# Moving the small arithmetic of the layer normalisations from VectorE to GpSimd

### Which function is being tuned?

```python
def _layernorm(x, axis=-1, eps=1e-05):
    m = jnp.mean(x, axis=axis, keepdims=True)
    v = jnp.var(x, axis=axis, keepdims=True)
    return (x - m) / jnp.sqrt(v + eps)
...
    sig = jax.nn.sigmoid(jnp.einsum('bsh,hk->bsk', x, W_ret) + b_ret)
    def ema_step(carry, s_t):
        xi = 0.5 * s_t + 0.5 * carry
        return (xi, xi)
    _, ret = jax.lax.scan(ema_step, ...)
    h = _layernorm(x + retention_output, ln1_scale, ln1_bias)
    ffn = jnp.einsum('bsf,fh->bsh', jax.nn.gelu(jnp.einsum('bsh,hf->bsf', h, W1) + b1), W2) + b2
    out = _layernorm(h + ffn, ln2_scale, ln2_bias)
...
    h = h + attn(_layernorm(h))
    h = h + moe(_layernorm(h))
```

### What was edited?

Only `bn_stats` stays on VectorE. The small instructions run on GpSimd, written anew with operations of two operands or one operand and two constants: 21 in place of 18. Each waits for the one that it reads. The splits that stood between VectorE's small steps now follow the statistics. The copies of `rs` and `nm` into `rz` and `nmz` move to GpSimd too, and the loop over the four middle steps is written out.

```diff
@@ -396,67 +396,62 @@
                     mm.then_inc(summed, 1)
-def ln_stats(V, dve, sem, seen, tiles, st, mv, rstd, nmr, fillers=0, filler=None, between=None):
-    n = len(tiles)
-    left = [fillers]
-    rstd, nmr = rstd[:, 0:n], nmr[:, 0:n]
-    diff, total, sq, var, half = (mv[:, j, 0:n] for j in range(5))
-    mean_e, sq_e, mean_o, sq_o = (st[:, 0:n, j] for j in (1, 2, 4, 5))
+LN_STEPS = 21
+def ln_stats(V, stats, tiles, st, between=None):
     for j, x in enumerate(tiles):
         if j == TB and between:
             between()
-        V.bn_stats(st[:, j, :], x).then_inc(sem, 1)
-    def after_last(k):
-        if left[0]:
-            left[0] -= 1
-            filler()
-        dve.wait_ge(sem, seen + k)
-    after_last(n)
-    V.tensor_tensor(diff, mean_e, mean_o, ALU.subtract).then_inc(sem, 1)
-    V.tensor_tensor(total, mean_e, mean_o, ALU.add).then_inc(sem, 1)
-    V.tensor_tensor(sq, sq_e, sq_o, ALU.add).then_inc(sem, 1)
-    after_last(n + 3)
-    V.scalar_tensor_tensor(out=diff, in0=diff, scalar=0.25, in1=diff, op0=ALU.mult, op1=ALU.mult).then_inc(sem, 1)
-    V.tensor_scalar(sq, sq, 1.0 / D, EPS, ALU.mult, ALU.add).then_inc(sem, 1)
-    k = n + 5
-    after_last(k)
-    V.tensor_tensor(var, sq, diff, ALU.add).then_inc(sem, 1)
-    after_last(k + 1)
-    V.tensor_scalar(half.bitcast(I32), var.bitcast(I32), 1, None, ALU.logical_shift_right).then_inc(sem, 1)
-    after_last(k + 2)
-    V.tensor_scalar(rstd.bitcast(U32), half.bitcast(I32), -1.0, RSQRT_SEED, ALU.mult, ALU.add).then_inc(sem, 1)
-    k += 3
-    for _ in range(3):
-        after_last(k)
-        V.scalar_tensor_tensor(out=half, in0=rstd, scalar=0.5, in1=rstd, op0=ALU.mult, op1=ALU.mult).then_inc(sem, 1)
-        after_last(k + 1)
-        V.tensor_tensor(half, half, var, ALU.mult).then_inc(sem, 1)
-        after_last(k + 2)
-        V.scalar_tensor_tensor(out=rstd, in0=half, scalar=1.5, in1=rstd, op0=ALU.subtract, op1=ALU.mult).then_inc(sem, 1)
-        k += 3
-    after_last(k)
-    V.scalar_tensor_tensor(out=nmr, in0=total, scalar=-0.5, in1=rstd, op0=ALU.mult, op1=ALU.mult).then_inc(sem, 1)
-    assert k + 1 == ln_signals(n) and left[0] == 0
-def ln_signals(n):
-    return n + 18
+        V.bn_stats(st[:, j, :], x).then_inc(stats, 1)
+def ln_chain(G, pool, chain, base, n, st, mv, rstd, nmr):
+    seen = [base]
+    rstd, nmr = rstd[:, 0:n], nmr[:, 0:n]
+    diff, total, sq, var, half, mean = (mv[:, j, 0:n] for j in range(6))
+    mean_e, sq_e, mean_o, sq_o = (st[:, 0:n, j] for j in (1, 2, 4, 5))
+    def link(ins):
+        seen[0] += 1
+        return ins.then_inc(chain, 1)
+    def wait(back=0):
+        pool.wait_ge(chain, seen[0] - back)
+    link(G.tensor_tensor(diff, mean_e, mean_o, ALU.subtract))
+    link(G.tensor_tensor(sq, sq_e, sq_o, ALU.add))
+    link(G.tensor_tensor(total, mean_e, mean_o, ALU.add))
+    wait(1)
+    link(G.tensor_scalar(sq, sq, 4.0 / D, 4.0 * EPS, ALU.mult, ALU.add))
+    link(G.tensor_tensor(diff, diff, diff, ALU.mult))
+    wait()
+    link(G.tensor_tensor(var, sq, diff, ALU.add))
+    link(G.tensor_scalar(mean, total, -0.5, None, ALU.mult))
+    wait(1)
+    link(G.tensor_scalar(rstd.bitcast(U32), var.bitcast(I32), -0.5, RSQRT_SEED, ALU.mult, ALU.add))
+    for last in (False, False, True):
+        wait()
+        link(G.tensor_tensor(half, rstd, rstd, ALU.mult))
+        wait()
+        link(G.tensor_tensor(half, half, var, ALU.mult))
+        wait()
+        link(G.tensor_scalar(half, half, -1.0 if last else -0.5, 3.0 if last else 1.5, ALU.mult, ALU.add))
+        wait()
+        link(G.tensor_tensor(rstd, rstd, half, ALU.mult))
+    wait()
+    link(G.tensor_tensor(nmr, mean, rstd, ALU.mult))
+    assert seen[0] - base == LN_STEPS
 W1_BEFORE_RET, W1_BEFORE_R, W2_BEFORE_H1 = 1, 4, 4
 GELU_BEFORE_TANH, GELU_BEFORE_N2, GELU_BEFORE_X, GELU_BEFORE_COPIES = 1, 2, 3, 5
-SPLITS_AFTER_SCAN, SPLITS_IN_LN = 2, 3
-ONE, TWO = ln_signals(TB), ln_signals(2 * TB)
+SPLITS_AFTER_SCAN = 2
 def attn_phase(nc, io, scratch, per, xs):
@@ -506,7 +501,7 @@
         st = [sb(f"st{j}", [P, 2 * TB, 6]) for j in range(2)]
-        mv = [sb(f"mv{j}", [P, 5, 2 * TB]) for j in range(2)]
+        mv = [sb(f"mv{j}", [P, 6, 2 * TB]) for j in range(2)]
         rs = [sb(f"rs{j}", [P, 2 * TB]) for j in range(2)]
         nm = [sb(f"nm{j}", [P, 2 * TB]) for j in range(2)]
@@ -523,7 +518,8 @@
         next_loaded, sh_high = sem("next_loaded"), sem("sh_high")
         w_high, w_low = sem("w_high"), sem("w_low")
         b_ret_halved, halves_made = sem("b_ret_halved"), sem("halves_made")
-        ln_a, ln_b, stats_kept = sem("ln_a"), sem("ln_b"), sem("stats_kept")
+        stats_a, stats_b, ln_a, ln_b = sem("stats_a"), sem("stats_b"), sem("ln_a"), sem("ln_b")
+        stats_kept = sem("stats_kept")
         x_ready, x_turned, x_copied, x_split = sem("x_ready"), sem("x_turned"), sem("x_copied"), sem("x_split")
         ret_mm, tanh_done, scanned, r_ready = sem("ret_mm"), sem("tanh_done"), sem("scanned"), sem("r_ready")
         r_turned, h1n_ready, h1_turned, h1_copied = sem("r_turned"), sem("h1n_ready"), sem("h1_turned"), sem("h1_copied")
@@ -546,13 +542,8 @@
         def iterations(eng, step):
-            step(0, 0), step(1, 1), step(2, 0)
-            with eng.Fori(0, (B - 4) // 2) as pair:
-                step(pair * 2 + 3, 1)
-                step(pair * 2 + 4, 0)
-            for i in range(B - 1, B + 3):
+            for i in range(B + 3):
                 step(i, i % 2)
         at = lambda i, n: type(i) is int and i == n
...
@@ -607,9 +591,35 @@
                 pool.wait_ge(z_rows, b + 1)
                 scatter(G, xs, ring, rt["slot_in"], b, scat)
+            def chain_b(i, n, kept, scaled):
+                pool.wait_ge(stats_b, all_b(i))
+                if kept:
+                    pool.wait_ge(x_ready, kept)
+                if scaled:
+                    pool.wait_ge(n2_ready, scaled)
+                ln_chain(G, pool, ln_b, chains_b(i - 1) if i >= 0 else 0, n, st[1], mv[1], rs[1], nm[1])
+            def chain_a(i, n, t, h1, z):
+                pool.wait_ge(stats_a, all_a(i))
+                if h1:
+                    pool.wait_ge(h1n_ready, h1)
+                if z:
+                    pool.wait_ge(z_ready, z)
+                    pool.wait_ge(stats_kept, 2 * z)
+                ln_chain(G, pool, ln_a, chains_a(i - 1), n, st[0], mv[0], rs[0], nm[0])
+                if t >= 0:
+                    pool.wait_ge(ln_a, chains_a(i))
+                    G.tensor_copy(slice_of(rz, t), rs[0][:, n - TB:n]).then_inc(stats_kept, 1)
+                    G.tensor_copy(slice_of(nmz, t), nm[0][:, n - TB:n]).then_inc(stats_kept, 1)
             def step(i, q):
                 front, mid, tail, last, more = parts(i)
                 f, m, t = i, i - 1, i - 2
+                if tail or more:
+                    chain_b(i, tiles_b(i), min(i + 1, B), max(i - 2, 0))
+                if front or tail:
+                    chain_a(i, tiles_a(i), t if tail else -1, min(i, B), max(i - 2, 0))
                 if front:
                     pool.wait_ge(x_ready, f + 1)
@@ -622,6 +632,7 @@
                     pool.wait_ge(routed, 1)
                     scatter_rows(0)
+            chain_b(-1, TB, 0, 0)
             iterations(pool, step)
             for b in range(1, SCATTERED_FIRST):
                 scatter_rows(b)
...
@@ -741,18 +752,14 @@
                         tiles += [Ht(t, j) for j in range(TB)]
                         if not front:
                             new_h()
-                    ln_stats(V, dve, ln_a, signals_a(i), tiles, st[0], mv[0], rs[0], nm[0], 
-                             SPLITS_IN_LN if mid and front else 0, splits, new_h if tail and front else None)
+                    if i >= 1:
+                        dve.wait_ge(ln_a, chains_a(i - 1))
+                    ln_stats(V, stats_a, tiles, st[0], new_h if tail and front else None)
                 splits(FB)
                 if more:
                     x_low(f + 1)
                 if mid:
                     residual(m, 1 - q, 0)
-                if tail:
-                    o = TB if front else 0
-                    dve.wait_ge(ln_a, signals_a(i) + (TWO if front else ONE))
-                    V.tensor_copy(slice_of(rz, t), rs[0][:, o:o + TB])
-                    V.tensor_copy(slice_of(nmz, t), nm[0][:, o:o + TB]).then_inc(stats_kept, 1)
                 if front:
                     h1_low(f, q, 0)
                 if front:
...
@@ -834,7 +841,7 @@
                     for k in range(GELU_BEFORE_TANH if front else 0, GELU_BEFORE_N2 if front else FB):
                         gelu_of(m, k, first)
                 if tail:
-                    act.wait_ge(ln_b, signals_b(i) + (TWO if more else ONE))
+                    act.wait_ge(ln_b, chains_b(i))
                     for j in range(TB):
                         a = normalise(n2[:, j, :], tokY[j], 1, j)
                     a.then_inc(n2_ready, 1)
...
```

(24 more changed lines are left out.)

### Where does the old version spend its time?

How to read it: one execution, slowest core, us unless ns; L and a number is a source line. 1 busy time by engine, 2 the same in 40 slices (tenths; PEclk the granted TensorE clock), 3 DMA queues, 4 the chain that set the end, 5 groups by cost and what they waited for, 6 DMA issues and landing times. The chain is left out here.

```text
span 704.8 us, 10666 instructions
## 1 busy us (share of the span) xinstructions
PE 497.0 (71%) x3788; PEld 454.8 (65%) x3788; DVE 492.0 (70%) x1267; ACT 286.2 (41%) x514; POOL 183.9 (26%) x211
## 2 busy tenths in 40 slices
PE   0004053048888898888898156939999999999895
PEld 0004053037877787777786036939999999999895
DVE  7999986386687786876966837524566666647786
ACT  1040221346477665775776435102444444422110
POOL 5869700100000000000000467730000000017774
PEclk9999999999999999999999579979999999999898
DMA  7900202461520110101000132255166666224444
GB/s 264 395 0 2 46 19 45 110 112 41 142 24 0 24 20 4 22 1 21 0 1 1 37 127 95 94 129 133 39 155 154 154 154 154 72 80 119 139 143 127
DMA packets 43010, 59.95 MB, mean 85 GB/s; under 512 B 11864, under 2 KB 37209, under 8 KB 42584
## 3 DMA queue, kind: packets, MB, share of 16 engines
q1 hardware_dynamic: 34728, 43.72, 22.0%
q0 software_dynamic: 7808, 15.67, 9.3%
q10 hardware_dynamic: 432, 0.02, 0.0%
HBM read 32.19 MB, written 27.26 MB: 84 GB/s over the span
## 5 line engine op out<-in xcount | busy, mean ns | idle before, releaser
L392 PE MATMUL psK<-pw_re,l_re 64*32 64x64 f32 x512 | 25.4, 310 | 95.3 <-DVEq L344 95.1
L392 PEld LDWEIGHTS psK<-pw_re,l_re 64*32 64x32 f32 x512 | 22.4, 148 | 96.0 <-DVEq L344 95.6
L1434 ACT ACTIVATE silu_g<-psGU 128x384 f32<-128x384 f32 (+1 forms) x64 | 33.9, 531 | 114.6 <-PE psGU L1504 114.6
L1149 POOL DMA_INDIRECT expert_rows<-ring,slot_in x48 | 53.2, 1109 | 96.4 <-DVEq L719 79.1
L1297 POOL DMA_INDIRECT ring<-expert_out,slot_out x24 | 25.7, 1069 | 172.2 <-DMA expert_out<-y_out 165.2
L1317 DVE TENSOR_TENSOR act_a<-silu_g,psGU 128x384 f32<-128x384 f32 (+1 forms) x64 | 38.5, 601 | 37.2 <-ACT silu_g L1434 37.0
L1502 PE MATMUL psGU<-job_x_hi,sh_w 128*128 128x384 f32 x128 | 47.1, 368 | 17.8 <-DVE act_a L1317 10.9
L618 POOL DMA_DIRECT2D H<-in_ln_bias x8 | 10.4, 1302 | 177.6 <-ACT xn L784 177.6
L801 ACT ACTIVATE g<-psF,b 128x384 f32<-128x384 f32 x64 | 37.6, 588 | 36.7 <-PE psF L923 36.3
L921 PE MATMUL psG<-sh_w,w 128*128 128x384 f32 x128 | 45.0, 351 | 10.7 <-DVE sh_w L638 10.6
L921 PE MATMUL psF<-h_hi,w 128*128 128x384 f32 x128 | 47.1, 368 | 4.9 <-DVE h_lo L670 3.1
(11 more groups left out here) (243 smaller groups left out, 1637.7 us busy)
## 6 DMA issues: line engine op xcount, KB each, us to landing
expert_rows<-H SPq DMA_DIRECT2D x10, 768.0 KB, 19.0
xin<-expert_rows SPq DMA_DIRECT2D x8, 960.0 KB, 11.5
expert_out<-y_out SPq DMA_DIRECT2D x16, 480.0 KB, 4.1
raw<-in_ex_w SPq DMA_DIRECT2D x8, 768.0 KB, 7.5
H<-in_ln_bias POOLq DMA_DIRECT2D x8, 384.0 KB, 7.5
out<-H SPq DMA_DIRECT2D x8, 384.0 KB, 2.9
raw<-in_raw_w SPq DMA_DIRECT2D x1, 2304.0 KB, 11.8
ssm_kernel<-k_out SPq DMA_DIRECT2D x16, 128.0 KB, 2.1
```

The source lines that it names most:

```text
L392: pe.matmul(out, l_re[r, h].rearrange("p c a -> p (c a)"), pw_re[r, h, 0:NB], start=True, stop=False)
L1149: G.indirect_dma_start(out=xs[:, :], out_offset=bass.IndirectOffsetOnAxis(ap=slot_in[:, k, b * TB + t:b * TB + t + 1], axis=0), in_=z_stag ...
L1434: A.activation(silu_g[par][:, 0:w], psGU[:, 2 * par, 0:w], ACT.Silu).then_inc(silu_ready, 1)
```

### How long did it take before?

| what | before |
|---|---|
| median of the timed runs | 705.67 us |
| profiled execution, span | 704.8 us |
| PE busy (share of the span) | 497.0 us (71%) |
| VectorE (DVE) busy | 492.0 us (70%) |
| ScalarE (ACT) busy | 286.2 us (41%) |
| GpSimd (POOL) busy | 183.9 us (26%) |
| start of `th` (L829) in successive middle steps | 222.44, 251.52, 280.17, 308.60 us |

### What was expected?

The prediction saw no engine saturated in the middle steps, with small steps on the hand-overs between engines. It added +3 us over six steps and +9 less 3 at the ends: +9 us, 714 us, range 702 to 724.

### Did it help?

Slower: a run takes 6.0% more time than it did.

The kernel got slower: the median of four runs is 747.27 us (746.43 to 748.84) against 706.54 us before (704.27 to 707.54), a ratio of 1.060 with a 95% interval of 1.058 to 1.063. All of it shows in the profiled executions too, 745.1 against 704.8 us.

A forecast was written before the change was run, and what follows sets the result against it.

The forecast's parts named there:

- The pace of small instructions: Both engines' chains: a dependent small instruction follows the last by 0.28 us on GpSimd (others 0.18), 0.20 us on VectorE.
- A chain of about 5.3 us: GpSimd's 21 small instructions: estimated 5.3 us per chain, against 3.1 us on VectorE without splits between, 4.4 with them.
- n2 starts about 2 us later: ScalarE, middle steps: n2 waits for group b, starts about 2 us later and stands ahead of the gelus.
- h1n moves by 1 us or so and still arrives in time: ScalarE, middle steps: h1n shifts by about 1 us without arriving late.
- Net about +0.5 us a step: Steps of the attention part: gains and losses net to +0.5 us a step, +3 us over six steps.
- lose nearly 2 us at the next hidden product: TensorE, middle steps: its next hidden product waits nearly as much as n2's delay of about 2 us.
- win 1.1 back at the last split: TensorE, middle steps: its 1.78 us wait before the last products shrinks by about 1.1 us, the last gelu split being freed.
- Four exposed chains at the ends, +9 less 3: Pipeline ends: four unhidden chains at +2.2 us give +9 us; splits and scan starting earlier on VectorE return some 3.
- The named way to be faster: Middle steps: VectorE's 6 us hold the step, GpSimd's chain near 4 us; 1.5 us less each, near 698 us; faster: 0.20.
- The other condition: Second requirement for the faster outcome near 698 us: GpSimd's chain takes near 4 us.

### Why was the prediction right or wrong?

It named the right way (slower) and part of the mechanism, but forecast +9 us, 714, where the kernel took 747.3 us, +41. The main cause: in the middle steps of the attention part the second normalisation (`n2`) starts 6.2 us after the tanh of the step and no longer 2.1, because the chain of small instructions that makes its scale and bias takes 7.7 us on GpSimd and took 3.2 on VectorE. TensorE may not turn `ret` before that normalisation is written, and waits 4.4 us in place of 1.1. With the chain of that group (the feed-forward sum and the next element's h) alone put back on VectorE the step shown fell from 32.7 to 28.7 us (28.65 before) and the kernel took 717.8 us beside 704.0. With one round of the inverse square root's iteration in place of three, so with a shorter chain still on GpSimd, it fell to 29.2 us and the kernel took 713.0 beside 704.0.

Point by point:

- **The pace of small instructions, 0.28 us for a dependent one on GpSimd, 0.20 on VectorE: right.** With VectorE's scan made to wait until the chain was done, the chain took 5.54 us, forecast 5.3. The Trainium skill, GPSIMD Engine Reference, section 4.1, calls GpSimd about twice slower for elementwise work with two inputs. On these tiles of six columns the trace has 1.4 (0.28 against 0.20), and the measurement decides.
- **"A chain of about 5.3 us": this term was mis-sized, because it took GpSimd as undisturbed; 7.68 us measured.** Five of 21 small instructions lasted 0.38 to 0.81 us beside VectorE's scan, sum and splits. With the scan made to wait for the chain all were 0.20 to 0.25 us. The change itself had freed VectorE to start the scan beside the chain, so it made its own collision.
- **"n2 starts about 2 us later": this term was mis-sized with it; 4.2 us measured.** The chain is 4.4 us longer, 2.3 us by more and slower instructions (5.54 less 3.23) and 2.1 us by the blocking (7.68 less 5.54).
- **"h1n moves by 1 us or so and still arrives in time": nearly.** The chain of h1n, the first normalisation, takes 6.6 us in place of 4.4 (with splits between), and TensorE waited 0.4 us for it in one of the four middle steps. It hid behind the greater delay of the second normalisation: with that one's chain back on VectorE, TensorE waited about 1.0 us for h1n in each of them.
- **"Net about +0.5 us a step": this is the step that failed most; it was +4.1 to +4.6 us.** The prediction let TensorE lose nearly 2 us at the next hidden product and win 1.1 back at the last split. (Its own two terms give nearly +0.9.) The win came as forecast: that wait fell from 1.78 to 0.71 us. But the loss is set by another wait, that of the turn of `ret`, which must have `n2`; it stops TensorE's whole program, and every later product, gelu and statistic of the step follows behind it. It grew by 3.3 us. TensorE's waits grew by 2.4 us net in the step measured, and the rest, 1.5 us, shows as longer busy time.
- **The clock was put at nothing.** After the 4.4 us wait the granted clock dipped, and the same matmuls were busy 1.5 to 2.0 us longer per step. With throw-away matmuls in the wait the clock stayed at the full level and the kernel was 35.3 us over the kernel before in place of 40.7, with steps shorter by 0.9 us on average. So the clock is 0.5 to 1.0 us a step of that busy time, and what makes the other 1.0 is open.
- **Four exposed chains at the ends, +9 less 3: about right at the start, far too small at the end.** The start of the pipeline gave 3.4 us (1.8 before the first tanh, 1.6 in step 0). But step 7 and the drain (the last steps, in which no new element enters) added 8.9 us, and the scatters that now stand behind the last chain in GpSimd's own order another 4.2 us. That order was visible in the diff. From the last tanh to the last gate result the kernel before took 72.4 us and the changed one 81.3; with only the chain of h1n and the new h on GpSimd it took 76.6, with only the chain of n2 and the next element's h on GpSimd 77.8. So both groups share in the drain's loss, 4.2 and 5.4 us when moved alone. In the second of these kernels the scatters had no chain in front of them, and the experts' part started 2.1 us after the last gate result and not 9.0.
- **The named way to be faster, that VectorE's 6 us per step hold it: not borne out.** VectorE was relieved of 5.2 us busy a step (16.6 in place of 21.8). With the shortened chain, of 5.1 us, it was as much, and the middle steps took 29.2 to 30.5 us, still over the 28.4 to 29.5 of before. The other condition, a chain near 4 us on GpSimd, was met in no run.

The parts add up: 3.4 us at the start, 21.1 in steps 2 to 6, 8.9 in step 7 and the drain, 4.2 by the scatters, 2.7 in the experts' part, together 40.3.

Open: the 2.7 us in the experts' part, which the change does not touch. It was 0.8 to 3.4 us longer than before in the profiled execution of all six changed kernels; no run here tells why.

### What carries over to other kernels?

Before moving a chain of dependent small instructions off a busy engine, find who waits for the chain's end, and compare the pitch of dependent instructions (the time from one start to the next, here 0.28 us against 0.20), not busy time. Here the chain that TensorE waited for cost 4 us a step and the other next to nothing in the middle of the pipeline. GpSimd was not independent of VectorE here (0.81 us in place of 0.20): look at which VectorE instructions with two SBUF inputs will run beside the chain. Look also at what stands behind the moved work in the receiving engine's own program, here the scatters that end the phase.

### What did the runs show of the hardware?

- A GpSimd instruction on six columns takes 0.20 us alone and up to 0.81 us beside a VectorE scan of 384 columns; beside VectorE's subtraction of 3072 columns (3.34 us) one took 3.23 us. VectorE's own scan kept its time (1.81 us for two, before and after).
- An indirect scatter issued by GpSimd, 0.97 us, took 3.49 us beside the same subtraction in the kernel before.
- TensorE's granted clock was 0.90 to 0.95 in the middle steps in which it waited 3.5 to 4.9 us in one piece, and 1.00 in the four middle steps of the kernel before, where the longest such wait was 1.8 us. Twenty useless matmuls in the wait kept it at 1.00. A shorter wait is no guarantee: in step 2 of the kernel before the clock was at 0.50 for some 3 us after a wait of 1.50 us (0.94 over the step), and with one round of the iteration it dipped after a wait of 1.75 us in one middle step and not in two others.
